# Last feed-forward chunk by plain products, a fourth weight place, and another order at the round ends

## What was changed

- The last chunk's output (units 60 to 63) no longer goes through seven-product rounds. It is 32 groups, one for each token block and quarter of the output columns, of 8 plain matmuls of 512 columns each. The first eight groups take quarter 0 of all blocks; then the blocks follow in order, three quarters each, and each block is normalised and stored when it is done.
- There are four weight places: unit 3 has its own and is loaded when the output projection of attention has ended; unit 62 goes to two freed pieces.
- After an "h" round, products 6 and 7 come first in the next round, then 4, 3, 2, 1, 5. The banks of the products and the hidden tiles' numbering change; products 4 and 3 of an output round wait for Gelu alone, products 2 and 1 for the hidden sums.
- Residual halves: six of the eight blocks go through DRAM instead of eight; GpSimd adds the halves once they are there, and VectorE takes them apart again in the last three rounds.

```diff
@@ TensorE
             for r in range(2, NR):
-                if r == R_END:
+                if is_h(r - 1):
                     m67(r - 1)
-                    ...
-                elif r > 2:
+                if r > 2:
                     m4(r)
-                    m3(r)
+                m3(r)
+                if is_h(r - 1):
+                    m2(r)
+                    m1(r)
+                else:
                     m67(r - 1)
-                ...
-                m1(r)
-                m2(r)
+                    m1(r)
+                    m2(r)
                 m5(r)
             m67(NR - 1)
+            def group(g, k0, k1):
+                s, e = GROUPS[g]
+                for k in range(k0, k1):
+                    h = hid(28 + k // 2)[:, ((3, 1) if s < 4 else (2, 0))[k % 2]]
+                    ins = t.matmul(end_bank(g), h[:, half(s % 4, 128)], tile_of(60 + e, k),
+                                   start=(k == 0), stop=(k == 7))
+                return ins
+            ...
+            for g in range(4):
+                end_wait(g)
+                group(g, 0, 6)
+            t.wait_ge(a_h, 64)
+            for g in range(4):
+                group(g, 6, 8).then_inc(pe_end, 1)
+            for g in range(4, 32):
+                end_wait(g)
+                group(g, 0, 8).then_inc(pe_end, 1)
@@ m4, m3, m1 and m2
                 elif is_h(r - 2):
-                    t.wait_ge(a_h, 2 * n_h(r - 2) + 2)
+                    t.wait_ge(a_h, 2 * n_h(r - 2) + 1)
                 ...
                 if not is_h(r):
-                    t.wait_ge(d_hs, 4 * UNITS[unit_of(r)][1] + 4)
+                    t.wait_ge(a_h, 8 * UNITS[unit_of(r)][1] + 8)
                 product(r, 4).then_inc(pe_m4, 1)
             def m1(r):
+                if not is_h(r):
+                    t.wait_ge(d_hs, 4 * UNITS[unit_of(r)][1] + 4)
@@ weight places
+def slot(n):
+    return n if n < 4 else (n - 1) % 3 if n < 62 else n - 58
@@ GpSimd
+            for s in range(7):
+                add_b2(s)
+            e.wait_ge(pe_wo, 32)
+            load_unit(3)
+            ...
-            for n in range(3, 64):
-                if n < 63:
-                    e.wait_ge(pe_m7, final_round(n - 3) + 1)
+            for n in range(4, 64):
+                e.wait_ge(pe_m7, final_round(n - 4 if n < 7 or n > 61 else n - 3) + 1)
                 load_unit(n)
@@ VectorE, behind the rounds
+            for i, (g, n) in enumerate(ADDS):
+                s, e = GROUPS[g]
+                v.wait_ge(pe_end, g + n)
+                ...
+                v.tensor_add(dst, src, dst).then_inc(d_end, 1)
+                if g >= 11 and e == 1:
+                    scales(s - 1)
+                v.wait_ge(d_end, i + 1)
+                for k in range(g, g + n):
+                    b, ep = GROUPS[k]
+                    v.bn_stats(ln_st[b][:, ep * 6:(ep + 1) * 6], res(b)[:, half(ep, 512)])
```

More of the change, by code:

```diff
@@ L34 @@
 ROUNDS = []
-for _n, (_kind, _c, _j) in enumerate(UNITS):
+for _n, (_kind, _c, _j) in enumerate(UNITS[:60]):
     if _kind == "h":
@@ L38, with added, landed @@
     else:
-        for _g in range(2 if _c < 7 else 1):
+        for _g in range(2):
             ROUNDS.append(("o", [(2 * _g + k, _j, _n) for k in range(2)]))
-for _t in (2, 3):
-    for _e in (0, 2):
-        ROUNDS.append(("o", [(_t, _e + k, 60 + _e + k) for k in range(2)]))
 NR = len(ROUNDS)
-R_END = NR - 8
+GROUPS = [(_s, 0) for _s in range(8)] + [(_s, _e) for _s in range(8) for _e in (1, 2, 3)]
+ADDS = [(_g, 2) for _g in range(0, 8, 2)]
+for _g in range(8, 32, 3):
+    ADDS += [(_g, 1), (_g + 1, 2)] if _g % 8 == 7 else [(_g, 2), (_g + 2, 1)]
+def added(g):
+    return 1 + max(i for i, (g0, _) in enumerate(ADDS) if g0 <= g)
+def slot(n):
+    return n if n < 4 else (n - 1) % 3 if n < 62 else n - 58
+def landed(n):
+    return 16 * ((n - 1) // 3 + 1) if 4 <= n < 62 else 16
 def is_h(r):
@@ L70, in n_o @@
     return r - n_h(r)
-BANK_OF = {3: 0, 5: 0, 4: 1, 2: 1, 7: 2, 1: 3, 6: 3}
-R_OFF = [0, 2048, 6144, 8192, 10240, 12288, 16384, 18432]
+BANK_OF = {1: 0, 6: 0, 4: 1, 2: 1, 3: 2, 5: 2, 7: 3}
+R_OFF = [16384, 18432, 10240, 12288, 6144, 8192, 0, 2048]
 V_SEQ = ([(0, b) for b in range(8)] + [(1, b) for b in range(8)]
@@ L227, in raw, with tile_of @@
         def raw(n):
-            return (X[:, 0:4096] if n == 63 else raw3[n % 3]).rearrange("p (b c) -> p b c", b=4)
+            return w_raw[slot(n)].rearrange("p (b c) -> p b c", b=4)
         def pair_sums(n):
-            a = {62: X[:, 4096:6144], 63: X[:, 8192:10240]}.get(n, ext_a[n % 2])
-            return a.rearrange("p (b c) -> p b c", b=2)
+            return ext_a[n % 2].rearrange("p (b c) -> p b c", b=2)
         def one_sum(n):
-            return {62: X[:, 6144:7168], 63: X[:, 10240:11264]}.get(n, ext_b[n % 2])
+            return ext_b[n % 2]
+        w62 = [bo_bc[:].bitcast(BF16)[:, 0:3072], H[:, 40960:41984]]
+        def tile_of(n, i):
+            if n == 62:
+                return w62[i // 6][:, half(i % 6, 512)]
+            return (X[:, 0:4096] if n == 63 else w_raw[slot(n)])[:, half(i, 512)]
         def weights(n, m):
@@ L273, in s4, with own_halves @@
             return s4_third if r == 2 else s4_buf[r % 2]
+        def own_halves(s):
+            x = res(s).rearrange("p (e h c) -> p e h c", h=2, c=256)
+            return (x[:, :, 0], x[:, :, 1]) if s < 4 else (x[:, :, 1], x[:, :, 0])
         consts_sb = sbuf("consts_sb", [128, 68], F32)
@@ L312, in fbank, with end_bank, outer @@
             return ps[:, o:o + 512 * n]
-        def every_other(r, i):
+        def end_bank(g, n=1):
+            o = ((4 * (NR % 2) + g) % 8) * 512
+            return ps[:, o:o + 512 * n]
+        def outer(r):
             o = 2048 * (r % 2)
-            return ps[:, o:o + 2048].rearrange("p (a b c) -> p a b c", a=2, b=2)[:, :, i, :]
+            return ps[:, o:o + 2048].rearrange("p (b c) -> p b c", b=4)[:, 0:4:3]
         s_bias, s_late = sem("s_bias"), sem("s_late")
@@ L331, in build @@
         s_wv1 = [sem(f"s_wv1{i}") for i in range(4)]
-        s_w = [sem(f"s_w{i}") for i in range(4)]
+        s_w = [sem(f"s_w{i}") for i in range(6)]
         s_wo = [sem(f"s_wo{i}") for i in range(16)]
@@ L335, in build @@
         s_x1w = [sem(f"s_x1w{i}") for i in range(3)]
-        s_res = sem("s_res")
+        s_res = [sem(f"s_res{i}") for i in range(6)]
         s_out = sem("s_out")
@@ L433, in _ @@
                 e.dma_start_transpose(x1t[:, :, half(s, 128)], x1bf[s % 2]).then_inc(s_xt[s], 16)
-                e.wait_ge(g_x1, s + 1)
-                e.dma_start(out=x1_scr[s * 128:(s + 1) * 128, :],
-                            in_=xb[s % 3]).then_inc(s_x1w[s % 3], 16)
+                if s < 6:
+                    e.wait_ge(g_b2, s + 1)
+                    e.dma_start(out=x1_scr[s * 128:(s + 1) * 128, :],
+                                in_=xb[s % 3]).then_inc(s_x1w[s % 3], 16)
                 if s + 3 < 8:
@@ L442, in _ @@
             e.wait_ge(pe_wo, 32)
[L443 to L446, removed]
+            for s in (0, 1, 4, 5, 2, 3):
+                if s < 3:
+                    e.wait_ge(s_x1w[s], 32)
+                if s == 3:
+                    e.wait_ge(pe_m7, final_round(3) + 1)
                 e.dma_start(out=res(s), in_=x1_scr[s * 128:(s + 1) * 128, :],
-                            ).then_inc(s_res, 16)
+                            ).then_inc(s_res[s], 16)
             def store(s, c0, c1):
@@ L452, in store @@
                             in_=res(s)[:, c0:c1]).then_inc(s_out, 16)
[L454 to L471, removed]
+            for s in range(7):
+                e.wait_ge(a_out, s + 1)
+                store(s, 0, 2048)
+            e.wait_ge(d_out, 1)
+            store(7, 0, 1024)
+            e.wait_ge(a_out, 8)
+            store(7, 1024, 2048)
+            e.wait_ge(s_out, 144)
         @block.gpsimd
@@ L544, in load_unit @@
             def load_unit(n):
-                dst = X[:, 0:4096] if n == 63 else raw3[n % 3]
-                load(dst, wu[n], s_w[3 if n == 63 else n % 3])
+                if n == 62:
+                    load(w62[0], wu[n, :, 0:3072], s_w[4])
+                    load(w62[1], wu[n, :, 3072:4096], s_w[4])
+                else:
+                    load(X[:, 0:4096] if n == 63 else w_raw[slot(n)], wu[n], s_w[slot(n)])
             load_unit(1)
@@ L553, in _ @@
             load_unit(2)
-            e.wait_ge(s_b2, 16)
[L556 to L564, removed]
@@ L566, in _, with add_b2 @@
-            for n in range(3, 64):
-                if n < 63:
-                    e.wait_ge(pe_m7, final_round(n - 3) + 1)
-                else:
-                    e.wait_ge(pe_m7, final_round(59) + 1)
-                load_unit(n)
[L573 to L582, removed]
+            def add_b2(s):
+                e.wait_ge(a_x1, s + 1)
+                e.tensor_tensor(xb[s % 3], xb[s % 3], b2v, ALU.add).then_inc(g_b2, 1)
@@ new lines, in add_halves @@
+            def add_halves(s):
```

(251 more changed lines are left out.)

92 lines of the change are left out of this document (19 added, 73 removed).

## The program it belongs to

```python
x = layernorm(x + attention(x))            # 16 heads of 128; q and k scaled by cos and sin
h = gelu(x @ proj1.T + proj1_bias)         # 2048 -> 8192
x = layernorm(x + h @ proj2.T + proj2_bias)  # 8192 -> 2048
```

## Baseline

| what | value |
|---|---|
| median time | 1833.13 us |
| profiled execution, its time | 1832.64 us |
| its span (slowest core; cores 1826.0 to 1831.1) | 1831.1 us |
| TensorE matmul busy | 1717.0 us (94%) |
| VectorE busy | 1122.3 us (61%) |
| ScalarE busy | 672.7 us (37%) |
| GpSimd busy | 211.1 us (12%) |
| a VectorE addition of 128x1024 from PSUM into the residual | 1224 ns |
| the same of 128x512 | 699 ns |

### One profiled run, no edit

The page is one execution under the profiler, slowest core; times in us unless marked ns, Lnnn a source line. Parts: engine busy times, 40 slices in busy tenths (PEclk is TensorE's granted clock), DMA queues, the critical chain, the costliest instruction groups (busy, mean ns, idle before and its releaser), DMA issues.

```text
span 1831.1 us, 26977 instructions; the slowest of 8 cores (1826.0 to 1831.1 us)
## 1 busy us (share of the span) xinstructions
PE 1717.0 (94%) x9754; PEld 935.1 (51%) x9754; DVE 1122.3 (61%) x1274; ACT 672.7 (37%) x765; POOL 211.1 (12%) x230
## 2 busy tenths in 40 slices
PE   7999999999999999999978999999999999999773
PEld 2444444444444444434433756657484756667462
DVE  5435666666565555688864756656575656566665
ACT  0135556555555555672222222231313222231213
POOL 3001000000010011011640000000000000000121
PEclk9999999999999999999999999999999999999886
DMA  8934323223252234385858656555555564555604
GB/s 136 172 85 85 75 67 82 68 69 73 72 104 60 64 59 76 57 142 146 223 167 219 88 76 92 78 85 84 86 86 83 80 90 75 90 79 84 92 1 184
DMA packets 63248, 175.40 MB, mean 96 GB/s; under 512 B 21468, under 2 KB 21520, under 8 KB 59024
## 3 DMA queue, kind: packets, MB, share of 16 engines
q0 software_dynamic: 31216, 115.93, 40.2%
q1 hardware_dynamic: 31904, 57.75, 10.0%
HBM read 253.30 MB, written 25.22 MB: 152 GB/s over the span
## 4 chain that ended last, share of the span: by engine, by line
PE 77%; DVE 9%; DMA 5%; DVEq 3%; issue 3%; SPq 2%; ACT 1%; POOL 1%; ACTq 0%; POOLq 0%
PE ps L878 18%; PE ps L884 16%; PE ps L588 12%; PE ps L597 11%; PE ps L592 6%; PE ps L739 6%; PE ps L799 6%; DVE H L1398 2%; DMA x_scr<-H 2%; SPq L433 2%; PE ps L768 1%; DVEq L1335 1%; DMA H<-wu 1%; DVE rec L1421 1%; DVE H L1336 1%
## 5 line engine op out<-in xcount | busy, mean ns | idle before, releaser
L1291 DVE TENSOR_TENSOR X<-X 128x1024 f32<-128x1024 f32 x224 | 274.5, 1225 | 244.3 <-ACT X L1044 237.1
L1044 ACT ACTIVATE X<-ps,neg_b 128x1024 bf16<-128x1024 f32 x256 | 285.0, 1114 | 246.4 <-PE ps L799 235.5
L597 PE MATMUL ps<-W,H 128*128 128x512 bf16 x768 | 188.7, 382 | 0.8 <-DMA W<-wvc 0.6
L1389 DVE TENSOR_TENSOR ps<-ps,H 128x512 f32<-128x512 f32 x96 | 67.0, 699 | 142.8 <-PE ps L878 93.1
L739 PE MATMUL ps<-X,H 128*128 128x512 bf16 x512 | 152.2, 379 | 2.1 <-ACT X L1044 1.7
L799 PE MATMUL ps<-X 128*128 128x512 bf16 x480 | 142.7, 379 | 0.5 <-DVE nprod L1233 0.4
L1093 ACT ACTIVATE ps<-ps 128x512 f32<-128x512 f32 x96 | 56.5, 588 | 224.4 <-PE ps L884 181.2
L592 PE MATMUL ps<-H,W 128*128 128x512 bf16 x512 | 130.3, 379 | 0.0
L588 PE MATMUL ps<-H 128*128 128x512 bf16 x512 | 129.6, 379 | 0.0
L588 PE MATMUL ps<-H,W 128*128 128x512 bf16 x512 | 127.9, 379 | 0.0
L1087 ACT ACTIVATE H<-ps 128x512 f32<-128x512 f32 x96 | 57.3, 598 | 189.2 <-PE ps L884 140.6
(11 more groups left out here) (202 smaller groups left out, 2788.5 us busy)
## 6 DMA issues: line engine op xcount, KB each, us to landing
W<-wu POOLq DMA_DIRECT2D x21, 1024.0 KB, 10.0
H<-wu POOLq DMA_DIRECT2D x21, 1024.0 KB, 10.0
b_bc<-wu POOLq DMA_DIRECT2D x21, 1024.0 KB, 10.1
H<-xtc POOLq DMA_DIRECT2D x16, 512.0 KB, 37.0
W<-wqt POOLq DMA_DIRECT2D x16, 512.0 KB, 7.4
xpieces<-xn SPq DMA_DIRECT2D x32, 256.0 KB, 2.7
xbo_scr<-xpieces SPq DMA_DIRECT2D x32, 256.0 KB, 3.6
H<-xbo_scr SPq DMA_DIRECT2D x8, 1024.0 KB, 7.0
```

The source lines that it names most:

```text
L597: return t.matmul(bank[b], x_t(blk // 4, i)[:, half(blk % 4, 128)], w[:, half(i % 4, 512)], start=(i == i0), stop=(i == i1 - 1))
L1044: a.activation(out=pbuf[n % 3], in_=pair[turn(h, tc) % 2], func=AF.Exp, bias=neg_b[:, h:h + 1]).then_inc(a_exp, 1)
L1291: v.tensor_add(acc, acc, pbuf[n % 3]).then_inc(d_acc, 1)
L1389: v.tensor_add(fbank(r, 3), fbank(r, 0), s4(r)).then_inc(d_t, 1)
```

## Expected

TensorE was taken to set the feed-forward's pace, so each of its waits is time. Span 1716.2 - 12.6 - 7.8 + 55.3 + 12 = 1763.1 us, plus 1.5 gives 1764.6; with some new waits 1767, from 1750 to 1790.

## On the chip

| | before | after |
|---|---|---|
| time, median of all executions | 1833.28 us | 1760.17 us |
| ratio, with its 95% interval | | 0.96 (0.9578 to 0.9621) |
| profiled execution, its time | 1832.64 us | 1759.97 us |
| its span (slowest core) | 1831.1 us | 1758.4 us |
| TensorE matmul busy | 1717.0 us (94%) | 1709.2 us (97%) |

What follows compares the result with a forecast made beforehand.

Steps and rivals of the forecast that it cites:

- The last chunk: After the last hidden product: 256 plain matmuls of 512 columns, nearly gapless, 55.3 us, plus 12 us behind, instead of 115 us.
- The waits of the middle: Feed-forward rounds: new place of products 6 and 7 and raw hidden tiles remove Gelu's 7.1 and the subtraction's 5.5 us.
- The fourth unit's own place: Fourth unit's load starts a round earlier, removing all 7.8 us of TensorE idle from its late load and subtraction.
- The 2.4 us that the forecast set aside beyond the sum for waits in new places: Some TensorE waits would come back in new places, so 1767 us was said instead of the summed 1764.6.
- the stalls feared of the new order: All 32 hidden rounds stalling about 3.4 us for a subtraction and two Gelus: 1875 us; chance of slower 0.02.

## Afterwards

### Why the prediction was right

It said 1767 us (1750 to 1790) by a sum of 1764.6, and the kernel takes 1760.17. The main cause of the gain is the last chunk: with plain products 64.5 us stand behind the last hidden product instead of 114.9, 50.4 of the 72.7 us between the two spans. The terms, one by one:

- **The last chunk: 67.3 us forecast (55.3 of matmuls, 12 behind), 64.5 measured (55.4 and 9.1).** Right, mechanism and size. The products of the seven-product scheme need only 49.8 us at the full clock, but of the 87.3 us that TensorE spent on them 24.9 were waits for VectorE, and the rest, some 12.6, is what matmuls took more in a stretch granted 0.80 of the clock on the mean: behind a wait their starts lie 0.21 us apart (1774.56, 1774.77, 1774.99), later 0.11 (1777.05, 1777.16, 1777.27). A seventh more multiplication without any sum of weights, hidden tiles or partial results ran 55.0 of 55.0 us busy at a granted clock of 1.00. The token order gave a part of its own: with the same 256 matmuls put in the order of the output's quarters, TensorE's part stayed as gapless, but 22.1 us stood behind it instead of 9.1 and the kernel took 1772.4 us.
- **The waits of the middle: 12.6 us forecast, 20.0 measured** (from 1000 us to the last hidden product TensorE's waits fell from 24.9 to 4.9 us). The two rows that the sum took, 7.1 us for Gelu and 5.5 for the hidden sums, were only a part of these waits: the same two waits in chunks whose hidden tiles lie in another buffer had rows of their own (2.8 and 2.2 us), and 7.3 us for weight sums stood beside them. The reason given was half right: it put the gain down to the new place of products 6 and 7 and to output rounds that begin on raw hidden tiles, as if both were needed. With the old order put back alone the kernel took 1761.15 us; with product 4's wait for the hidden sums put back alone 1759.33; with the old order and product 4's waits for both Gelus and for the sums put back together 1781.8, with 16.6 us of waits for Gelu and hidden sums between 1020 and 1650 us, as before. So the looser waits are enough with the old order; that the new order is enough without them is shown by a run for the hidden sums and only by the trace for Gelu, which ends 0.9 us before the product that would wait for it (an estimate from 1116.70 and about 1117.6 us). Only without both do these waits return. Those for weight sums stay away even then, and what removed them is open.
- **The fourth unit's own place: 7.8 us forecast, and this step failed.** The 7.3 us wait at unit 3 did go, but a wait of 9.8 us came a little earlier, so that all waits at the beginning of the feed-forward fell by 2.7 us only (17.5 to 14.8), and even these hold a gain of 6.9 us that the forecast did not name, from a ScalarE copy that no longer stands behind a normalisation. The step took the effect of the early load without pricing the work that the change puts on GpSimd at the same time: the additions of the residual halves. While they ran, VectorE's subtraction for unit 2, 1.23 us by itself, took 11.15 us, and TensorE waited for it. The trace of the kernel before had such a case, a VectorE addition of 2.83 us instead of 0.68 beside a GpSimd addition, so the price could have been seen. With these additions cut to 8 columns a block, and all transfers left, the subtraction took 1.23 us and the kernel 1746.56 and 1749.05 us. And with unit 3 loaded late again in that kernel it took 1745.48 us: the own place itself gives nothing there. The new order needs the unit later, and the load took some 12 us instead of 18.4; which of the two is enough was not tried.

So one gain was put too high by 5.1 us and two too low by 7.4 and 2.8; together they make 5.1 us, against the 4.7 by which the forecast span of 1763.1 us stood above the measured 1758.4. That the sum came so close is in part luck: the error of the middle and that of the own place nearly cancel. The 2.4 us that the forecast set aside beyond the sum for waits in new places were not needed on top: the one such wait of size, the 9.8 us, belongs to the fourth unit's term, and in the middle no wait is longer than 0.3 us, so that the stalls feared of the new order did not come.

What no run took apart is how much of the last chunk's 31.9 us on TensorE is owed to the missing waits and how much to the clock; the rows give 24.9 and some 12.6 us against 5.5 us more of multiplication, and since the slow matmuls stand behind the waits the two need not be independent.

### What to carry to other kernels

A scheme that saves multiplications paid here only while its side work hid behind other products: at the end of the kernel, where nothing follows, a seventh more multiplication by plain matmuls took 32 us less than the seven-product rounds with their sums. Let outputs become complete one after the other instead of all at the end (12 to 13 us here), and count the rows of a wait over all the buffers it turns up under. Before trusting a gain from an earlier load, look at what else the change moves into the same stretch: here an addition on an engine that was 11% busy cost more (a wait of 9.8 us) than the load could give (7.3).

### What the runs showed of the hardware

Additions on GpSimd held up VectorE's bf16 tensor-by-tensor operations on SBUF: 11.15 us instead of 1.23 beside four additions of 128x1024 f32, 2.84 us instead of 0.68 beside one; with the additions cut to 8 columns both were back at 1.23 and 0.69. Each ended 1.1 and 0.55 us after the last GpSimd addition beside it, about its own time later. The kernel before had the same in its last chunk:

```profile
1733.64 3.17 POOL L576 TENSOR_TENSOR H<-H 128x1024 f32<-128x1024 f32 x1 [16.76 <-DVE H L1398]
1734.54 2.83 DVE L1330 TENSOR_TENSOR X<-b_bc 128x1024 bf16<-128x1024 bf16 x1
```

VectorE's additions from PSUM kept their time in the same stretch (1.23 us at 959.95, while GpSimd added). One bf16 addition from SBUF did too (1.27 us at 961.09); there the GpSimd addition that began 0.15 us later took 3.33 us instead of 2.34. The Trainium skill, page "SBUF — State Buffer", section "Who interferes with whom", says that a VectorE instruction with two SBUF inputs contends with a GpSimd instruction that reads SBUF, that the shared port pair is an exclusive lock, and that issue order decides who blocks. The trace agrees that it is blocking rather than a slower rate, and at 961.09 us that the later one waits. It does not show that the block ends with one instruction: the subtraction was held from 965.20 us past the end of the fourth addition at 975.26, although its recorded start is 0.07 us before the first of the four (965.27) and GpSimd did nothing but issue a load between the third and the fourth (972.15 to 972.91).
